# A graph network's message layers: attribute sums as two f32r products over split rows, the first layer's placed behind the graph convolution

## The chip, the cores and the metric

The kernel runs on one core of a Trainium2 chip. The metric is the device time of one execution in microseconds (us). TensorE (PE; its weight loads are PEld) multiplies, VectorE (DVE) and ScalarE (ACT) do arithmetic on rows, GpSimd (POOL) does some of it and issues gathers, SyncE (SP) issues most transfers.

## The reference, cut to what matters

512 nodes of 512 features and 8704 edges with 64 attributes each go through four blocks: attention, an edge network, a graph convolution with 16 hidden features, and three message layers. The change touches the last block (x here is a normalised node matrix h):

```
for i in range(3):
    msg = concat([x[src], edge_features]) @ Ws[i] + bs[i]      # Ws[i]: (512 + 64, 512)
    agg = segment_sum(msg, tgt)
    x = relu(layer_norm(x + agg, gammas[i], betas[i]))
```

Summing over edges commutes with the product: with C the count matrix (targets by sources), agg = (C x) Ws[i][:512] + A Ws[i][512:] + deg bs[i]. A is the sum of the attributes of a node's incoming edges (512 x 64), deg the number of them. A and deg are the same in all three layers.

## The kernel before, in words

Every engine runs its own program, in order; semaphores tie them. Nodes stand in four tiles of 128. A plain fp32 product runs on TensorE as two passes over its columns (two records in the profile). A matrix in f32r takes one pass at less precision; where fp32 precision is wanted, both factors are split into a high part (a copy rounded to f32r) and a low part (the rest), and three f32r products replace one: `split_product`, L741 to L743.

**Attribute sums.** The counting loop at the start leaves in `ea_sums` (L560) the transposed sums of the attributes' high halves (rows 0 to 63) and low halves (rows 64 to 127). Behind attention's output projection (`project`, L735) TensorE folds them (L918, L919: two fp32 products with an identity, 64 output rows, 512 columns) and adds deg as row 64 (L921: four fp32 products of a ones column with the four tiles of the transposed counts `CT`). ScalarE takes the 65 rows back into `ea_sums` (L599, the name `EAT`). In TensorE's program this block stands ahead of the transposes (L729) of the first layer norm's result, in ScalarE's program its copy stands ahead of the copies of those transposes (L492) and of the inverse deviations of tiles 2 and 3 (L479, L481), for which VectorE's second step of the norm (L1391) waits. Behind them comes the feed-forward part (first product again L735, from 209 us).

**Graph convolution.** Behind the edge blocks come the node update (L1017, L1088), a layer norm, and the small products (L1099 to L1141). L1141 is the last: four fp32 products, one for each tile, into banks 4 to 7. VectorE adds each to the residual (L1567, semaphore x3_ready), makes statistics; ScalarE makes h and its high part (L704), GpSimd the low part (L461, semaphore m_lo). While this goes on ScalarE makes the high parts of `CT` and of the message weights (L694, L687), GpSimd the low parts (L452, L445).

**Message layers.** A hardware loop on TensorE runs three times. First the aggregation: for each source tile c, four times three f32r products (48 in all, L741 to L743) into banks 0 to 3; tile c waits for m_lo. ScalarE and VectorE take the banks as `hT_hi` (L710) and `hT_lo` (L1579). Then for each target tile t: one fp32 product of `EAT` (65 rows) with the layer's attribute weights and bias `we_flat` (L1158, two passes), and 12 f32r products. VectorE normalises a tile when it is done (L1585, L1185, L1188, L1387, L1391), ScalarE makes h and its high part, GpSimd the low part; the next layer's aggregation of that tile waits for them. In the last layer VectorE adds a sixth step (L1600) and SP stores the tile. The attribute weights and biases are loaded by SP in six transfers at L321 and L322, when the node update has read the space they go to.

## Time and profile before

| | us |
|---|---|
| median of 3 runs | 805.03 (804.56 to 807.37) |
| profiled execution, its own time | 808.34 |
| its span | 806.6 |
| TensorE busy | 752.0 |
| VectorE busy | 611.0 |
| ScalarE busy | 425.8 |
| GpSimd busy | 285.3 |

Times in the trace count from the start of the span; 1.7 us of the execution's own time lie outside it. The profiled execution is 3.3 us above the median of the runs. A record of a matmul is longer than the distance to the next one, as matmuls are pipelined: distances between starts tell what each costs.

### The profile page before, as it was taken

To read this page: it belongs to the slowest core of one execution; us is meant where nothing else is said; L and a number is where in the kernel's file an instruction comes from. 1 tells how busy PE (TensorE), PEld (TensorE's weight loads), DVE (VectorE), ACT (ScalarE), POOL (GpSimd) and SP (SyncE) were. 2 spreads that over 40 slices of the span, in tenths; PEclk is the share of its full clock that TensorE was granted. 3 is DMA by queue.
4 is the path that set the end of the run, shared out by engine and by line. 5 is a ranking of instruction groups with operands and counts; after the bars stand their busy time and mean duration, and the time that the engine had idled before them with its cause. 6 is when DMAs were issued, how large, how long until landed. Compare 5 with 4: busy or idle time off the path is not lost.

```text
span 806.6 us, 13093 instructions
## 1 busy us (share of the span) xinstructions
PE 752.0 (93%) x3677; PEld 561.7 (70%) x3678; DVE 611.0 (76%) x1117; ACT 425.8 (53%) x841; POOL 285.3 (35%) x296
## 2 busy tenths in 40 slices
PE   6898888899899997999999999999999999779996
PEld 4666776563357445888888888888888744647774
DVE  7988778997546517899999999999999726545567
ACT  3443112341442206887888888878888524542340
POOL 2411301001230067666666666656650002262120
PEclk9999999999999998999999999999999999569999
DMA  9621405004100368876755555555560200000001
GB/s 239 212 93 65 139 1 193 16 1 144 27 0 1 130 163 209 193 179 165 174 117 123 117 123 123 122 113 121 123 120 7 79 1 20 1 1 1 0 0 52
DMA packets 41770, 74.83 MB, mean 93 GB/s; under 512 B 12771, under 2 KB 17275, under 8 KB 41358
## 3 DMA queue, kind: packets, MB, share of 16 engines
q0 software_dynamic: 18448, 46.33, 25.3%
q1 hardware_dynamic: 23294, 28.13, 11.1%
q8 instruction: 16, 0.26, 0.1%
q14 instruction: 12, 0.10, 0.0%
HBM read 66.85 MB, written 7.60 MB: 92 GB/s over the span
## 4 chain that ended last, share of the span: by engine, by line
PE 76%; DVE 14%; issue 3%; ACT 3%; POOL 1%; DMA 1%; DVEq 0%; ACTq 0%; SPq 0%; POOLq 0%
PE banks L735 9%; PE banks L1011 8%; PE banks L999 8%; PE banks L1000 8%; PE banks L998 8%; PE banks L741 4%; PE banks L742 4%; PE banks L743 4%; PE banks L976 4%; PE banks L764 2%; PE banks L1017 2%; PE banks L993 2%; PE banks L981 2%; PE banks L982 2%; DVE smx L1325 2%
## 5 line engine op out<-in xcount | busy, mean ns | idle before, releaser
L414 POOL DMA_INDIRECT WA<-dst_table,idx_now x68 | 114.0, 1676 | 20.7 <-issue 20.7
L999 PE MATMUL banks<-w_lo,h_hi 128*128 128x512 f32 x272 | 108.2, 398 | 0.0
L1000 PE MATMUL banks<-w_hi,h_lo 128*128 128x512 f32 x272 | 108.0, 397 | 0.0
L998 PE MATMUL banks<-w_hi,h_hi 128*128 128x512 f32 x272 | 107.7, 396 | 0.0
L405 POOL DMA_INDIRECT WA<-src_table,idx_now x68 | 72.8, 1070 | 36.7 <-POOL idx_now L401 26.3
L1011 PEld LDWEIGHTS banks<-oh,mB 128*128 128x128 f32 x600 | 77.4, 192 | 7.5 <-issue 1.5
L1011 PE MATMUL banks<-oh,mB 128*128 x600 | 74.2, 269 | 0.9 <-issue 0.9
L1462 DVE SCALAR_TENSOR_TENSOR mB<-uB,banks 128x512 f32<-128x512 f32 x68 | 46.8, 688 | 23.5 <-ACT uB L636 22.7
L634 ACT ACTIVATE uB<-uB 128x512 f32<-128x512 f32 x68 | 43.0, 633 | 33.2 <-DVE uB L1484 32.8
L1000 PEld LDWEIGHTS banks<-w_hi,h_lo 128*128 128x128 f32 x272 | 51.7, 190 | 12.0
L999 PEld LDWEIGHTS banks<-w_lo,h_hi 128*128 128x128 f32 x272 | 51.5, 189 | 11.8
L764 PE MATMUL banks<-oh_cnt,oh_src 128*128 128x512 f32 x136 | 49.9, 449 | 8.9 <-DVE oh_cnt L1216 8.7
L998 PEld LDWEIGHTS banks<-w_hi,h_hi 128*128 128x128 f32 x272 | 51.6, 190 | 9.3
L631 ACT ACTIVATE eA<-banks 128x512 f32<-128x512 f32 x66 | 39.5, 599 | 26.0 <-PE banks L982 25.1
L400 POOL COPY idx_now<-src_i 128x2 int32 (+1 forms) x34 | 13.9, 410 | 107.5 <-PE banks L982 52.7
L1484 DVE SCALAR_TENSOR_TENSOR uB<-eB 128x512 f32<-128x512 f32 x68 | 47.4, 698 | 2.3
L1458 DVE SCALAR_TENSOR_TENSOR uA<-eA 128x512 f32<-128x512 f32 x66 | 45.8, 693 | 3.6
L1477 DVE SCALAR_TENSOR_TENSOR mA<-uA,banks 128x512 f32<-128x512 f32 x66 | 45.3, 686 | 2.4 <-ACT uA L647 2.1
L976 PE MATMUL banks<-ident,WA 128*128 128x128 f32 x272 | 41.8, 277 | 5.3 <-DMA WA<-dst_table,idx_now 3.9
L1471 DVE TENSOR_TENSOR h_lo<-mA,h_hi 128x512 fp32r<-128x512 f32 x66 | 45.2, 685 | 0.0
L479 ACT ACTIVATE lnv<-bn_mv,eps_c 128x1 f32<-128x1 f32 x40 | 11.7, 292 | 62.6 <-DVE bn_mv L1188 62.6
L636 ACT ACTIVATE uB<-uB 128x512 f32<-128x512 f32 x68 | 43.0, 633 | 2.2
(274 smaller groups left out, 1802.0 us busy)
## 6 DMA issues: line engine op xcount, KB each, us to landing
WA<-in_L_gnn_W SPq DMA_DIRECT2D x6, 1024.0 KB, 6.9
eaT<-eaT_dram SPq DMA_DIRECT2D x34, 128.0 KB, 2.3
WA<-in_L_gnn_W POOLq DMA_DIRECT2D x4, 1024.0 KB, 10.5
eaT_dram<-eaT_out SPq DMA_DIRECT2D x3, 1280.0 KB, 4.5
WA<-in_L_gnn_Ws SPq DMA_DIRECT2D x3, 1024.0 KB, 5.6
WA<-in_edge_attr SPq DMA_DIRECT2D x2, 768.0 KB, 10.3
WA<-src_table,idx_now POOLq DMA_INDIRECT x68, 3.5
WA<-dst_table,idx_now POOLq DMA_INDIRECT x68, 4.8
```

The lines of the kernel that those rows point to most:

```text
L405: eng.indirect_dma_start(out=G[:, 2 * k + j, :], out_offset=None, in_=src_table, in_offset=bass.IndirectOffsetOnAxis(ap=idx_now[:, k, j:j ...
L414: eng.indirect_dma_start(out=G[:, 2 * k + j, :], out_offset=None, in_=dst_table, in_offset=bass.IndirectOffsetOnAxis(ap=idx_now[:, k, 2 + ...
L735: mm = eng.matmul(to, a, b, start=(j == 0), stop=(j == len(lhs) - 1))
L764: eng.matmul(bank[2 * (g % 2) + t][:, :], oh_src[:, q, t * P:(t + 1) * P], oh_cnt[:, q, :], start=first, stop=False, skip_group_check=True)
L976: eng.matmul(bank[p][:, (2 * c + j) * P:(2 * c + j + 1) * P], G[:, 2 * g + j, f], ident[:, :], is_transpose=True, start=(c == 0 and j == 0 ...
L998: eng.matmul(to, hi, w2_hi[:, c, :], start=False, stop=False)
L999: eng.matmul(to, hi, w2_lo[:, c, :], start=False, stop=False)
L1000: mm = eng.matmul(to, lo, w2_hi[:, c, :], start=False, stop=(c == NT - 1))
L1011: eng.matmul(bank[4 + t][:, ws(w)], mB[:, q, t * P:(t + 1) * P], oh[:, q, ws(w)], start=False, stop=False, skip_group_check=True)
L1458: eng.scalar_tensor_tensor(uA[:, p, :], eA[:, p, :], 2.0, eA[:, p, :], ALU.add, ALU.mult).then_inc(s["sqA"], 1)
L1462: eng.scalar_tensor_tensor(mB[:, q, :], uB[:, p, :], 1.0, bank[2 + p][:, :], ALU.subtract, ALU.mult, reverse0=True).then_inc(s["mishB"], 1)
L1484: eng.scalar_tensor_tensor(uB[:, 1 - p, :], eB[:, 1 - p, :], 2.0, eB[:, 1 - p, :], ALU.add, ALU.mult).then_inc(s["sqB"], 1)
```

## The change

The diff (most unchanged lines around the changes are left out):

```diff
--- before.py
+++ after.py
@@ -77,8 +77,10 @@
         CT = sb("CT", [P, NT, N])
-        ea_sums = sb("ea_sums", [P, N])
-        EAT = ea_sums[0:DE + 1, :]
+        with ExitStack() as a:
+            ea_sums = sb("ea_sums", [P, N], to=a)
+        ea_both = sb("ea_both", [P, N], f32r)
+        but_high = sb("but_high", [P, 1])
         deg = sb("deg", [P, NT])
@@ -99,6 +101,9 @@
             sums_c = sb("sums_c", [P, 4, N], i32, to=a)
+        with ExitStack() as a:
+            sb("w2_hi_below", [P, NT * D], to=a)
+            we_parts = sb("we_parts", [P, LAYERS, D], to=a)
         w2_hi = sb("w2_hi", [P, NT, D], f32r)
@@ -111,9 +116,13 @@
         G = WA[:, 0:2, :].rearrange("p s (j d) -> p (s j) d", d=D)
-        we_flat = WA[0:DE + 1, 3, :]
 
         CT_i = CT.bitcast(i32)
+        ea_deg = w1c_hi
+        we_raw = WA[:, 3, 0:LAYERS * D].rearrange("p (l d) -> p l d", d=D)
+        we_high = w2_hi[:, 0:LAYERS, :]
+        we_low = w2_lo[:, 0:LAYERS, :]
+        we_now = WA_r[:, 3, 0:LAYERS * D].rearrange("p (l d) -> p l d", d=D)
 
@@ -191,7 +200,7 @@
             s_ready s_masked s_max s_sub s_exp s_sum s_log s_rec att_ready av_done av_taken
-            eat_ready eat_taken hb_done wo_ready y1_ready y_scaled ff_hi ff_lo ff1_ready ff1_taken ff2_ready y2_ready
+            eat_ready eat_taken eat_low hb_done wo_ready y1_ready y_scaled ff_hi ff_lo ff1_ready ff1_taken ff2_ready y2_ready
             x1_ready
@@ -317,9 +326,14 @@
             eng.wait_ge(s["u_ready"], NT)
-            for l in range(LAYERS):
-                eng.dma_start(we_flat[0:DE, l * D:(l + 1) * D], ins["L3_gnn_Ws"][l, D:D + DE, :]).then_inc(s["we_in"], 16)
-                eng.dma_start(we_flat[DE:DE + 1, l * D:(l + 1) * D], ins["L3_gnn_bs"][l:l + 1, :]).then_inc(s["we_in"], 16)
+            attribute_weights = ins["L3_gnn_Ws"][:, D:D + DE, :].rearrange("l p d -> p l d")
+            for at in (0, DE):
+                eng.dma_start(we_raw[at:at + DE, :, :], attribute_weights).then_inc(s["we_in"], 16)
+            eng.wait_ge(s["consts"], 11)
+            eng.dma_start(we_parts[0:DE, :, :], attribute_weights).then_inc(s["we_in"], 16)
+            for at in (DE, DE + 1, DE + 32):
+                eng.dma_start(we_parts[at:at + 1, :, :], ins["L3_gnn_bs"].rearrange("(a l) d -> a l d", a=1)
+                              ).then_inc(s["we_in"], 16)
             for t in range(NT):
@@ -436,12 +450,14 @@
             gather_dst((2 * QUADS - 1) % 4, (2 * QUADS - 1) // 4)
+            eng.wait_ge(s["preB"], T)
+            eng.memset(we_parts[:, :, :], 0.0).then_inc(s["consts"], 1)
 
...
                     at = slice((NT * l + c) * D, (NT * l + c + 1) * D)
-                    eng.wait_ge(s["hi_done"], 3 * NT + FT + NT * (l + 1 if l else 0) + c + 1)
+                    eng.wait_ge(s["hi_done"], 3 * NT + FT + (0, 2 * NT, 3 * NT + 2)[l] + c + 1)
                     eng.tensor_tensor(wx_lo[:, at], wx_raw[:, at], wx_hi[:, at].bitcast(f32), ALU.subtract
@@ -596,7 +612,7 @@
                     eng.wait_ge(s["eat_ready"], 1)
-                    eng.activation(EAT[:, :], bank[6][0:DE + 1, :], ACT.Copy).then_inc(s["eat_taken"], 1)
+                    eng.activation(ea_both[:, :], bank[6][:, :], ACT.Copy).then_inc(s["eat_taken"], 1)
                 if t:
@@ -693,6 +709,13 @@
             high_weights(1)
+            eng.wait_ge(s["we_in"], 96)
+            eng.activation(we_high, we_raw, ACT.Copy).then_inc(s["hi_done"], 1)
+            eng.activation(ea_deg[0:DE, :], ea_both[0:DE, :].bitcast(f32), ACT.Copy).then_inc(s["eat_taken"], 1)
+            eng.wait_ge(s["eat_ready"], 2)
+            eng.activation(ea_deg[DE:P, :], bank[2][DE:P, :], ACT.Copy).then_inc(s["eat_taken"], 1)
+            eng.wait_ge(s["hi_done"], 3 * NT + FT + 3 * NT + 1)
+            eng.activation(we_now, we_parts[:, :, :], ACT.Copy).then_inc(s["hi_done"], 1)
             eng.wait_ge(s["a2_ready"], 1)
@@ -915,10 +938,10 @@
 
-            eng.matmul(bank[6][0:DE, :], ident[:, 0:DE], ea_sums[:, :], start=True, stop=False)
-            eng.matmul(bank[6][0:DE, :], ident[:, DE:P], ea_sums[:, :], start=False, stop=True)
-            for c in range(NT):
-                mm = eng.matmul(bank[6][DE:DE + 1, :], ones[:, 0:1], CT[:, c, :], start=(c == 0), stop=(c == NT - 1))
+            for half in (0, DE):
+                for at in (0, DE):
+                    mm = eng.matmul(bank[6][at:at + DE, :], ident[:, half:half + DE], ea_sums[:, :],
+                                    start=(half == 0), stop=(half == DE))
             mm.then_inc(s["eat_ready"], 1)
@@ -932,7 +955,7 @@
                         [hT[:, c, :] for c in range(NT)]).then_inc(s["ff1_ready"], 1)
-            eng.wait_ge(s["eat_taken"], 1)
+            eng.wait_ge(s["eat_low"], 1)
 
@@ -1091,6 +1114,10 @@
 
+            for t in range(NT):
+                mm = eng.matmul(bank[2][DE:P, t * P:(t + 1) * P], deg[:, t:t + 1].to_broadcast([P, DE]), ident[:, :],
+                                start=(t == 0), stop=(t == NT - 1), skip_group_check=True)
+            mm.then_inc(s["eat_ready"], 1)
             eng.wait_ge(s["l2_in"], 96)
@@ -1141,9 +1168,19 @@
 
+            def attributes(t, l):
+                at = slice(t * P, (t + 1) * P)
+                for sums, weights in ((ea_both, we_high), (ea_deg, we_low)):
+                    eng.matmul(bank[4 + t][:, :], sums[:, at], weights[:, bass.ds(l, 1), :].rearrange("p a d -> p (a d)"),
+                               start=sums is ea_both, stop=False)
+
+            eng.wait_ge(s["eat_low"], 3)
+            for t in range(NT):
+                eng.wait_ge(s["x3_ready"], t + 1)
+                attributes(t, 0)
             eng.wait_ge(s["lo_done"], 3 * NT + FT + 2 * NT)
-            eng.wait_ge(s["we_in"], 32 * LAYERS)
-            with eng.Fori(0, LAYERS) as l:
+
+            def message_layer(l, first=False):
                 for c in range(NT):
@@ -1155,7 +1192,8 @@
                     at = slice(t * P, (t + 1) * P)
-                    eng.matmul(bank[4 + t][:, :], EAT[:, at], we_flat[:, bass.ds(l * D, D)], start=True, stop=False)
+                    if not first:
+                        attributes(t, l)
                     for c in range(NT):
@@ -1163,6 +1201,10 @@
                     mm.then_inc(s["m_msg"], 1)
+
+            message_layer(0, first=True)
+            with eng.Fori(1, LAYERS) as l:
+                message_layer(l)
 
@@ -1378,6 +1420,7 @@
 
+            eng.tensor_scalar(but_high[:, :], ident[:, DE:DE + 1], ident[:, DE + 32:DE + 33], -1.0, ALU.add, ALU.add)
             eng.wait_ge(s["hT_ready"], NT)
@@ -1398,6 +1441,9 @@
                     affine(LN_A, t - 1, 0, brow[:, G1, :], brow[:, BE1, :], h).then_inc(s["h_ready"], 1)
+            eng.wait_ge(s["eat_taken"], 1)
+            eng.tensor_tensor(ea_both[DE:P, :], bank[6][DE:P, :], ea_both[DE:P, :].bitcast(f32), ALU.subtract
+                              ).then_inc(s["eat_low"], 1)
             plus_be2()
@@ -1560,6 +1606,12 @@
             eng.scalar_tensor_tensor(each, each, 0.0, by_tile, ALU.max, ALU.mult).then_inc(s["t2_done"], 1)
+            eng.wait_ge(s["eat_taken"], 3)
+            eng.tensor_tensor(ea_deg[DE + 32:P, :], bank[2][DE + 32:P, :], ea_deg[DE + 32:P, :].bitcast(f32), ALU.subtract
+                              ).then_inc(s["eat_low"], 1)
+            eng.wait_ge(s["hi_done"], 3 * NT + FT + 3 * NT + 2)
+            eng.scalar_tensor_tensor(we_low, we_now.bitcast(f32), but_high[:, 0:1], we_parts[:, :, :], ALU.mult, ALU.add
+                                     ).then_inc(s["eat_low"], 1)
             for t in range(NT + 1):
...
```

In words. The folding block now makes the 64 folded rows twice, in rows 0 to 63 and 64 to 127 of bank 6 (four fp32 products with 64 output rows each, no degree row). ScalarE rounds all 128 rows to f32r as `ea_both`; VectorE then replaces rows 64 to 127 by what the rounding left. So one f32r product with `ea_both` takes high and low rows of the sums against weights whose high part stands in both halves (`we_high`). The second, with `ea_deg` and `we_low`, takes the high sums (rows 0 to 63) against the weights' low part, and in rows 64 and up the degree against the bias and its rounding rest. The degree rows are made by four fp32 products with the identity into the upper half of bank 2, behind the node update. `we_parts` is zeroed by GpSimd once the edge blocks' second layer is through, and four of SP's transfers go into it and wait for that. ScalarE gets four copies (two of 1536 columns) ahead of its copy `a2` (L697), VectorE two operations behind the small vectors (L1562). `attributes` is called for the first layer behind L1141, as soon as L1567 has read the tile's bank; in the layers after it at the place of the old product. The loop runs twice, and the first layer stands written out ahead of it.

## Rows read from the trace of the kernel before

**Rows 1.** The page: the chain that ended last, shares of the span by engine.

```profile
PE 76%; DVE 14%; issue 3%; ACT 3%; POOL 1%; DMA 1%; DVEq 0%; ACTq 0%; SPq 0%; POOLq 0%
```

**Rows 2.** Timeline of TensorE, 188 to 206 us (start, length, engine, line, operation, count).

```profile
198.12 1.07 PE L918 MATMUL banks<-ea_sums,ident 128*64 128x512 f32 x2
...
199.99 3.59 PE L921 MATMUL banks<-CT,ones 128*1 128x512 f32 x8
...
203.51 1.09 PE L729 MATMUL banks<-ident,h 128*128 128x128 f32 x8
```

**Rows 3.** Timeline of all engines, 183 to 225 us; in brackets idle before and releaser.

```profile
205.38 0.75 DVE L1391 SCALAR_TENSOR_TENSOR h<-y,rstd,brow 128x512 f32<-128x512 f32 x1 [4.80 <-ACT rstd L481]
...
209.04 16.13 PE L735 MATMUL banks<-hT,WA 128*128 128x512 f32 x33 [0.75 <-ACT hT L492]
```

**Rows 4.** Timeline of TensorE, 176 to 187 us: fp32 products 128 and 64 columns wide.

```profile
177.56 2.75 PE L863 MATMUL banks<-hT,v 128*128 128x256 f32 x12
...
180.24 1.95 PE L871 MATMUL banks<-WA,v 128*64 128x256 f32 x16
```

**Rows 5.** Timeline of TensorE, VectorE and GpSimd, 712 to 734 us.

```profile
711.60 4.22 PE L1141 MATMUL banks<-l2w,a 128*128 128x512 f32 x6
...
717.14 0.75 DVE L1567 SCALAR_TENSOR_TENSOR xres<-banks,dinv,xres 128x512 f32<-128x512 f32 x1
...
717.33 1.28 POOL L461 TENSOR_TENSOR h_lo<-h,h_hi 128x512 fp32r<-128x512 f32 x1 [5.71 <-ACT h_hi L704]
...
718.66 0.80 PE L741 MATMUL banks<-WA_r,h_hi 128*128 128x512 f32 x1 [2.83 <-POOL h_lo L461]
```

**Rows 6.** Timeline of TensorE, 730 to 806 us: attribute products of three tiles.

```profile
732.73 1.02 PE L1158 MATMUL banks<-WA,ea_sums 65*128 x2
...
736.38 1.02 PE L1158 MATMUL banks<-WA,ea_sums 65*128 x2
...
784.27 1.02 PE L1158 MATMUL banks<-WA,ea_sums 65*128 x2
```

**Rows 7.** Timelines of VectorE and GpSimd, 716 to 762 us: a layer's first and last steps.

```profile
736.65 0.69 DVE L1585 TENSOR_TENSOR y<-banks,h 128x512 f32<-128x512 f32 x1 [2.41 <-PE banks L743]
...
753.41 1.31 POOL L461 TENSOR_TENSOR h_lo<-h,h_hi 128x512 fp32r<-128x512 f32 x1 [2.66 <-ACT h L718]
```

**Rows 8.** Timeline of VectorE, 756 to 806 us: last layer, first two tiles.

```profile
788.20 0.69 DVE L1585 TENSOR_TENSOR y<-banks,h 128x512 f32<-128x512 f32 x1 [2.41 <-PE banks L743]
...
792.12 0.68 DVE L1585 TENSOR_TENSOR y<-banks,h 128x512 f32<-128x512 f32 x1
```

**Rows 9.** Stretches of one us (PE, PEld, DVE, ACT, POOL; then granted clock).

```profile
718.00:719.00 1.00, 0.34 (x1) 0.34 (x2) 0.89 (x3) 0.97 (x3) 0.61 (x1) 0.50 0.00 0
...
724.00:725.00 1.00, 1.00 (x4) 0.81 (x3) 0.00 (x0) 0.29 (x1) 1.00 (x2) 0.59 0.00 0
```

**Rows 10.** Timeline of all engines, 685 to 712 us: what the added work stands in.

```profile
687.19 1.02 PE L729 MATMUL banks<-ident,h 128*128 128x128 f32 x4 [2.10 <-ACT h L486]
...
706.68 4.94 POOL L445 TENSOR_TENSOR WA_r<-WA,wx_hi 128x512 fp32r<-128x512 f32 x4 [2.61 <-DVE t L1562]
...
709.08 0.60 ACT L697 ACTIVATE a<-banks 128x512 f32<-128x512 f32 x1 [7.00 <-PE banks L1136]
...
711.85 0.75 DVE L1567 SCALAR_TENSOR_TENSOR xres<-banks,dinv,xres 128x512 f32<-128x512 f32 x1 [5.25 <-PE banks L1141]
```

**Rows 11.** GpSimd's zeroing of 512 columns; the edge blocks' last mask and scatter.

```profile
L370 POOL MEMSET l2w<- 128x512 f32 x1 | 0.5, 543 | 0.0
...
647.14 0.48 DVE L1464 TENSOR_SCALAR oh<-iota_n,dst_f 128x512 f32<-128x512 f32 x1
...
649.41 1.10 PE L1011 MATMUL banks<-oh,mB 128*128 x8 [0.89 <-issue]
```

**Rows 12.** The page: slow loads of 1 MB, us to landing; SP's first load at L321.

```profile
WA<-in_L_gnn_W POOLq DMA_DIRECT2D x4, 1024.0 KB, 10.5
...
670.52 0.56 SPq L321 DMA_DIRECT2D WA<-in_L_gnn_Ws  x1
```

## The prediction, written before the changed kernel was run

> **What bounds the kernel now.** I read the chain of waits first: three quarters of it lie on TensorE [rows 1], so a product taken out counts only where TensorE is what the next step waits for. Then I read the timelines of the three places that the change touches, engine by engine, for who waits for whom.
>
> At 198 us TensorE is the bound. The folding block starts at 198.12, its degree products at 199.99, and only at 203.51 do the transposes start [rows 2]. ScalarE's copy and all that follows it wait for the block: VectorE has stood idle for 4.80 us when it starts the norm's second step at 205.38, and the feed-forward part starts at 209.04, 5.53 us behind the transposes' start [rows 2, 3]. Nothing else is late here: the whole chain hangs on the block's end.
>
> In the message layers TensorE has no gap, but VectorE and GpSimd are close behind. TensorE takes 3.65 us for a target tile (732.73 to 736.38) and 25.77 us for a layer (784.27 less 732.73, halved) [rows 6]. From the end of a layer's first tile VectorE starts 0.27 us later (736.65) and GpSimd's fourth low part ends at 753.41 + 1.31 = 754.72, 18.07 us after that start [rows 6, 7]. In the last layer VectorE needs 3.92 us for a tile (788.20 to 792.12) [rows 8], more than TensorE's 3.65: behind its first tile, VectorE sets the end.
>
> Ahead of them, L1141 ends at 711.60 + 4.22 = 715.82, then TensorE stands for 2.83 us until GpSimd's low part ends at 717.33 + 1.28 = 718.61 [rows 5]. It resumes at a granted clock of 0.50, which is 1.2 GHz, and is back at 2.4 GHz only late in the stretch that begins at 724 (0.59 over it) [rows 9].
>
> **Part 1, the folding block.** Now it lasts 203.51 - 198.12 = 5.39 us. Eight passes of 512 columns took 3.52 us, 0.44 each [rows 2]. The new block has eight passes too (four fp32 products), with 64 output rows, alternating between lower and upper half. The nearest rows for that are attention's: 16 passes 64 wide, alternating in the same way, in 1.95 us (0.122 each), against 12 passes 128 wide of the same length in 2.75 us (0.229 each) [rows 4]. So neighbours overlap, at 0.53 of the price. The block takes 8 x 0.44 x 0.53 = 1.87 us and saves 3.52; without overlap it takes 3.52 and saves 1.87. I take the first. The Trainium skill (TensorE: Matmul & The Clock Gate, Part 3, Packing small matmuls) speaks against it: weight loads overlap products in flight only where the row groups differ, and here all are the same. That is the first rival. VectorE's subtraction behind the norm (about 0.7 us, as its 512-wide steps in rows 7) stands ahead of additions that nothing wants before the first feed-forward result; cost nothing. `but_high` is one column: nothing.
>
> **Part 2, the products in the layers.** An f32r product costs (3.65 - 0.88) / 12 = 0.231 us, the old fp32 one 0.88 [rows 2, 6]. A tile takes 12 x 0.231 = 2.77 us in the first layer and 2.77 + 0.46 = 3.23 in the others. On TensorE alone that is 4 x 0.88 + 8 x 0.42 = 6.9 us. But it is not all on the path:
> First tile of the first layer: 0.88 saved.
> From there to the second layer's first tile: TensorE alone would need 3 x 2.77 + 48 x 0.231 + 3.23 = 22.6 us. The other engines' chain needs 0.27 + 18.07, a semaphore of 0.05 (718.61 to 718.66), the last 12 products of the aggregation (2.77) and the tile (3.23): 24.39. That rules: 25.77 - 24.39 = 1.38 saved, and TensorE gets a new wait for the fourth m_lo.
> From there to the third layer's first tile: TensorE alone 24.0, the chain 24.39 again: 1.38 saved.
> Last layer, tiles 2 to 4: VectorE's 3.92 a tile hides them: nothing.
> Sum 3.64 us; some 3.3 us of TensorE's saving go into waiting. Were the chain shorter than I read it, at most 0.4 more would come out of the third layer.
>
> **Part 3, the gap and the clock.** The attribute products of tiles 1 to 3 follow L1141 at once (715.82 to 717.2), tile 4's wait for L1567 at 717.14 + 0.75 = 717.89 and end at 718.4 at full clock, 718.8 at half [rows 5]: at worst 0.2 us past m_lo. The 2.83 us of idling shrink to under 1 us in two pieces. The aggregation now takes 732.73 - 718.66 = 14.07 us, at full clock 48 x 0.231 = 11.09 [rows 5, 6]: 2.98 are lost to the half clock. If TensorE comes in from L1141 at full clock and is no longer idle, it stays there. The bounds are 0 and 2.98. The later low parts are in time for the faster pace: GpSimd needs 1.28 us for one [rows 5], TensorE 2.77 for a group. I take 2.98 for the profiled execution and 2.0 for the median, as the clock need not fall as badly in every execution before, nor hold in each one after.
>
> **Part 4, what is added.** Degree products: four small fp32 products in the 2.10 us in which TensorE waits for h (687.19, where four transposes take 1.02) [rows 10]. ScalarE: 2 x 3 x 0.60 + 2 x 0.60 = 4.8 us of copies in an idle time of 7.00; uncovered, they would cost their length [rows 10]. VectorE: 0.7, and about 3 x 0.75 for `we_low`, 3 us in an idle time of 5.25 [rows 10]. GpSimd's zeroing: 3 x 0.543 = 1.63 us [rows 11]. It starts when the edge blocks' last second layer is through, beside VectorE's last steps. The last mask ends at 647.14 + 0.48 = 647.62, while TensorE is occupied with itself until 649.41 - 0.89 = 648.52: a slack of 0.90 [rows 11]. Between no delay and 1.63 less 0.90, I take 0.2. The Trainium skill (SBUF - State Buffer, Who interferes with whom) has GpSimd and a two-port VectorE operation lock each other out for a whole instruction; by it the cost would be the upper end, 0.7. SP's wait for the zeroing is long met when it issues the loads.
>
> **Sum.** Against the execution's own 808.34 us: 3.52 + 3.64 + 2.98 - 0.2 = 9.9, so 798.4. Its own time is 3.3 above the median of 805.03; against that, 3.52 + 3.64 + 2.0 - 0.2 = 9.0, so 796.1 us.
>
> **Rivals.**
> The halves don't overlap: 1.65 less, 797.7. Against it the rows of the same form; for it, that both halves stream the same matrix. 0.12.
> The half clock stays: TensorE enters the aggregation at 1.2 GHz anyway, as after a gap not quite closed: 798.1. For it, that the clock was back in the last part of L1141 only and could be lost again. 0.16. Both together: 799.7, 0.06.
> VectorE's `we_low` is held by GpSimd's four subtractions from 706.68 to 711.62 [rows 10]; then it ends at 713.9, and L1567 starts 2.0 late: 798.1. 0.03.
> The change doesn't do what it says: two f32r products cost what the fp32 one did. Then Part 2 gives 0.88 + 0.96 + 0 = 1.8 and the sum 797.9. Against it, 0.231 a product. 0.03.
> Slower: ScalarE's first copy waits for six loads, three of them now of 384 KB, ahead of `a2`. From a landing at 709.08 - 4.8 = 704.3 each us is paid, and past 713.3 the kernel is slower. SP issues from 670.52; six loads one after another at the slow row's 10.5 us [rows 12] land at 733.5: 29 us late, 825. Transfers that overlap, of a third of that size, make it unlikely. 0.02.
>
> **How the numbers follow.** The forecast has 0.58, the rivals 0.42. What a measurement of this kernel can tell from no change is about 0.5%, 4.0 us: the border is 801.0. All but the last case lie below it; half of the two rivals together, whose other terms may fall short too, I count as the same. Faster 0.95, same 0.03, slower 0.02. The range: downward the forecast with 2.98 instead of 2.0 for the clock, 0.4 from Part 2, and the feed-forward part's half clock gone by luck (33 passes in 16.13 instead of 33 x 0.44 = 14.5, 1.6) [rows 3]: 793.1. Upward both rivals together and the zeroing's 0.5: 800.2. So 793.1 to 800.2.
>
> **What would show it.** The transposes start 1.9 us behind the folding block's start and the feed-forward part 5.5 us later. L1141's successor is an f32r product in its bank, the aggregation starts within 0.2 us of m_lo at a granted clock of 1.00 and takes 11.1 us. TensorE waits for GpSimd's m_lo before the fourth group of the second layer's aggregation (some 1.5 us) and a little before that of the third; first attribute products of layers two and three stand 24.4 us apart. The last four tiles stay 3.92 us apart. Wrong would be a `a2` copy that starts later than its bank is ready, or a clock of 0.50 in the first aggregation.

## The result and the profile after

| | us |
|---|---|
| before, median of 5 runs | 805.03 (804.56 to 807.37) |
| after, median of 5 runs | 800.33 (797.73 to 801.95) |
| ratio after to before | 0.9929, 95% interval 0.9904 to 0.9955 |
| profiled execution, own time / span, before | 808.34 / 806.6 |
| profiled execution, own time / span, after | 800.37 / 798.8 |

Two more runs of the kernel before were made beside those of the changed one; its median stayed the same. The change makes the kernel faster by 0.7%. The forecast was 796.1 us; the median of 800.33 lies 0.1 above the upper end of its range, the 799.3 that the ratio gives lies inside it. Of the forecast gain of 9.0 us the medians show 4.7, the ratio 5.7 (3.6 to 7.7).

**The page after**: first line, then the busy time of each engine, then the chain that ended last. TensorE is busy for 9.8 us less, and its share of the chain has gone from 76% to 74% [rows 1], VectorE's from 14% to 17%.

```profile
span 798.8 us, 13098 instructions
PE 742.2 (93%) x3681; PEld 558.6 (70%) x3682; DVE 617.5 (77%) x1121; ACT 430.1 (54%) x845; POOL 290.7 (36%) x297
PE 74%; DVE 17%; ACT 4%; issue 3%; DMA 1%; POOL 0%; DVEq 0%; ACTq 0%; SPq 0%; POOLq 0%
```

**Folding block**, timeline of all engines after, 197 to 208 us (start, length, engine, line, operation, count; in brackets idle before and releaser).

```profile
198.41 1.94 PE L943 MATMUL banks<-ea_sums,ident 128*64 128x512 f32 x8
...
200.28 1.09 PE L752 MATMUL banks<-ident,h 128*128 128x128 f32 x8
200.39 0.60 ACT L615 ACTIVATE ea_both<-banks 128x512 fp32r<-128x512 f32 x1 [6.48 <-PE banks L943]
...
202.15 0.75 DVE L1434 SCALAR_TENSOR_TENSOR h<-y,rstd,brow 128x512 f32<-128x512 f32 x1 [1.29 <-ACT rstd L497]
...
204.38 0.69 DVE L1445 TENSOR_TENSOR ea_both<-banks,ea_both 64x512 fp32r<-64x512 f32 x1
...
205.81 2.54 PE L758 MATMUL banks<-hT,WA 128*128 128x512 f32 x3 [0.75 <-ACT hT L508]
```

From the block's first start to the first transpose it is 1.87 us, where it was 5.39 [rows 2]. VectorE waits for the inverse deviations 1.29 us instead of 4.80, and the feed-forward part starts 3.23 us earlier [rows 3], although the block itself starts 0.29 later. L1445, the added subtraction, delays nothing: TensorE has long gone on when it ends.

**End of the edge blocks**, timeline of all engines after, 637 to 651 us, and two stretches of one us (PE, PEld, DVE, ACT, POOL; granted clock).

```profile
639.10 1.59 POOL L454 MEMSET we_parts<- 128x1536 f32 x1 [42.71 <-PE banks L1023]
...
639.70 1.27 DVE L1527 TENSOR_SCALAR eB<-eB 128x512 f32<-128x512 f32 x1 [0.32 <-ACT eB L667]
...
643.06 0.69 DVE L1508 SCALAR_TENSOR_TENSOR mB<-uB,banks 128x512 f32<-128x512 f32 x1 [1.36 <-ACT uB L652]
643.67 0.48 DVE L1510 TENSOR_SCALAR oh<-iota_n,dst_f 128x512 f32<-128x512 f32 x1
645.90 1.21 PEld L1034 LDWEIGHTS banks<-oh,mB 128*128 128x128 f32 x8 [1.83 <-issue]
645.90 1.39 PE L1034 MATMUL banks<-oh,mB 128*128 x8 [1.70 <-issue]
...
647.23 1.88 PE L772 MATMUL banks<-zrow 1*128 1x512 bf16 x4
```

```profile
645.00:646.00 1.00, 0.10 (x1) 0.10 (x1) 0.00 (x0) 0.00 (x0) 0.00 (x0) 1.00 0.00 0
...
647.00:648.00 1.00, 1.00 (x4) 0.38 (x4) 0.00 (x0) 0.00 (x0) 0.00 (x0) 0.50 0.00 0
```

The zeroing takes 1.59 us and VectorE's `TENSOR_SCALAR` beside it 1.27; it ends at 640.97, just behind the zeroing at 640.69. TensorE then stands idle for 1.70 us ahead of the last scatter products, where it was 0.89 [rows 11], and the closing products behind them run at a granted clock of 0.50, which is 1.2 GHz.

**Behind the graph convolution**, timelines after of TensorE, ScalarE and VectorE, 682 to 718 us.

```profile
682.69 1.09 PE L1118 MATMUL banks<-ident,deg 128*64 128x128 f32 x8
...
702.30 1.48 ACT L718 ACTIVATE WA_r<-we_parts 128x1536 fp32r<-128x1536 f32 x1
707.11 0.60 ACT L720 ACTIVATE a<-banks 128x512 f32<-128x512 f32 x1 [3.34 <-PE banks L1163]
...
705.39 2.21 DVE L1613 SCALAR_TENSOR_TENSOR w_lo<-WA_r,but_high,we_parts 128x1536 fp32r<-128x1536 f32 x1
709.88 0.75 DVE L1619 SCALAR_TENSOR_TENSOR xres<-banks,dinv,xres 128x512 f32<-128x512 f32 x1 [2.28 <-PE banks L1168]
...
712.70 0.79 PE L1174 MATMUL banks<-w_hi,ea_both 128*128 128x512 f32 x1
...
715.98 0.50 PE L1174 MATMUL banks<-w_hi,ea_both 128*128 128x512 f32 x1 [1.06 <-DVE xres L1619]
...
716.78 0.47 PE L764 MATMUL banks<-WA_r,h_hi 128*128 128x512 f32 x1
```

ScalarE is idle for 3.34 us between its four added copies and `a2`, VectorE for 2.28 between `we_low` (L1613) and L1619: both are covered. The gap of 2.83 us [rows 5] is broken up, and the aggregation starts at full clock.

One thing in this stretch does come later than before. VectorE starts on the sum of the small aggregation (L1601 after, L1555 before) after an idle time of 3.01 us instead of 2.65; the first row is from the timeline after, the second from that of before.

```profile
703.63 0.23 DVE L1601 TENSOR_TENSOR t<-banks,t 128x64 f32<-128x64 f32 x1 [3.01 <-PE banks L1138]
...
705.60 0.23 DVE L1555 TENSOR_TENSOR t<-banks,t 128x64 f32<-128x64 f32 x1 [2.65 <-PE banks L1111]
```

TensorE's next products wait for this chain, for 1.52 us instead of 1.16, so the 0.36 goes through to all that follows.

**Message layers**, timelines after of VectorE, TensorE and GpSimd, 727 to 785 us: the first step of each layer, the norm's first affine step (L1430: less the mean, times the gain), GpSimd's fourth low part with the product that waits for it, and one pair of attribute products.

```profile
731.08 0.69 DVE L1637 TENSOR_TENSOR y<-banks,h 128x512 f32<-128x512 f32 x1 [1.55 <-PE banks L766]
...
736.26 1.52 DVE L1430 SCALAR_TENSOR_TENSOR y<-y,bn_mv,WA 128x512 f32<-128x512 f32 x1
...
755.52 0.69 DVE L1637 TENSOR_TENSOR y<-banks,h 128x512 f32<-128x512 f32 x1 [1.98 <-PE banks L766]
...
779.97 0.69 DVE L1637 TENSOR_TENSOR y<-banks,h 128x512 f32<-128x512 f32 x1 [2.01 <-PE banks L766]
783.89 0.68 DVE L1637 TENSOR_TENSOR y<-banks,h 128x512 f32<-128x512 f32 x1
```

```profile
747.81 1.27 POOL L477 TENSOR_TENSOR h_lo<-h,h_hi 128x512 fp32r<-128x512 f32 x1 [2.66 <-ACT h L741]
```

```profile
749.13 0.50 PE L764 MATMUL banks<-WA_r,h_hi 128*128 128x512 f32 x1 [0.88 <-POOL h_lo L477]
...
752.02 0.40 PE L1174 MATMUL banks<-w_hi,ea_both 128*128 x1
...
752.48 0.40 PE L764 MATMUL banks<-wx_hi,hT_hi 128*128 x1
```

The layers start 24.44 and 24.45 us apart, as worked out from the other engines' chain (24.39). The fourth low part ends at 749.08, 18.00 us behind the layer's first step, and TensorE, which had a gap nowhere here before, waits for it for 0.88 us, and for 0.26 for the third. A pair of attribute products costs 0.46. The last tiles are still 3.92 us apart.

The table sets the profiled executions against the forecast for them. The first column names what is measured.

| from, to | forecast | before | after | difference |
|---|---|---|---|---|
| folding block to the transposes | -3.52 | 5.39 | 1.87 | -3.52 |
| last but one `mB` of the edge blocks to the first copy of their sums | +0.2 | 8.89 | 10.84 | +1.95 |
| first low part of h to the first copy of the aggregation | -2.98 | 13.50 | 10.76 | -2.74 |
| that copy to the first layer's first step | -0.88 | 5.82 | 4.96 | -0.86 |
| first layer's first step to the second's | -1.38 | 25.78 | 24.44 | -1.34 |
| second layer's to the third's | -1.38 | 25.77 | 24.45 | -1.32 |

These sum to -7.83, the spans differ by 7.8. The stretches between the rows differ too, and cancel: 1.09 us less from the feed-forward part's start to the edge loop's end, 0.40 more between the edge blocks and the first low part of h (0.36 of it the step at L1601), 0.44 more behind VectorE's last step, 0.29 more ahead of the folding block. The profiled execution of before lies above all five of its runs and that of after among its five, so the 8.0 us between their own times became 4.7 between the medians. The experiments say which of the terms belong to every execution.

### The profile page after: what moved, and what is told of

Same layout as the page of the kernel before. It is cut to its first block, busy times and chain, and to the rows that moved or that the text cites. A ratio compares the mean times of both kernels' runs of the same rounds, so it can differ in the third digit from the quotient of the medians.

```text
span 798.8 us, 13098 instructions
## 1 busy us (share of the span) xinstructions
PE 742.2 (93%) x3681; PEld 558.6 (70%) x3682; DVE 617.5 (77%) x1121; ACT 430.1 (54%) x845; POOL 290.7 (36%) x297
## 4 chain that ended last, share of the span: by engine, by line
PE 74%; DVE 17%; ACT 4%; issue 3%; DMA 1%; POOL 0%; DVEq 0%; ACTq 0%; SPq 0%; POOLq 0%
PE banks L758 9%; PE banks L1034 8%; PE banks L1023 8%; PE banks L1022 8%; PE banks L1021 8%; PE banks L999 4%; PE banks L764 4%; PE banks L766 3%; PE banks L765 3%; PE banks L787 2%; PE banks L1040 2%; PE banks L1016 2%; PE banks L1005 2%; PE banks L1004 2%; DVE bn_st L1227 2%
## 5 line engine op out<-in xcount | busy, mean ns | idle before, releaser
L414 POOL COPY idx_now<-src_i 128x2 int32 (+1 forms) x34 | 16.2, 476 | 104.1 <-DMA src_table<-y 51.4
```

## Experiments

Each ratio is to the kernel before, taken in the same series of runs, with its 95% interval.

**1. The zeroing.** My theory after the result: it is the zeroing that costs more than 0.2. This kernel is the changed one with one wait moved, so that GpSimd zeroes when the edge blocks' sums are complete.

```diff
-            eng.wait_ge(s["preB"], T)
+            eng.wait_ge(s["agg_ready"], 1)
             eng.memset(we_parts[:, :, :], 0.0).then_inc(s["consts"], 1)
```

> The changed kernel, with GpSimd's zeroing moved behind the end of the edge blocks (agg_ready), where VectorE waits for the node update. Theory: the zeroing holds VectorE's step at L1527 (1.27 us instead of 0.42) and so the last scatter and all behind it: the step is back at 0.42, TensorE's wait ahead of the last scatter falls from 1.70 to about 0.89 us, and from the last mask on everything comes 0.8 us earlier than in the changed kernel; own time of the profiled execution about 799.5, ratio to the kernel before about 0.992. Rival: the step was long for another reason (ScalarE, or the first touch of something): 1.27 and 1.70 stay.

797.30 us (796.11 to 803.95), ratio 0.9918 (0.9887 to 0.9948). Timeline of VectorE and TensorE of this kernel, 637 to 645 us:

```profile
637.97 0.43 DVE L1527 TENSOR_SCALAR eB<-eB 128x512 f32<-128x512 f32 x1 [0.32 <-ACT eB L667]
...
640.48 0.69 DVE L1508 SCALAR_TENSOR_TENSOR mB<-uB,banks 128x512 f32<-128x512 f32 x1 [1.36 <-ACT uB L652]
...
643.32 1.10 PE L1034 MATMUL banks<-oh,mB 128*128 x8 [0.85 <-issue]
644.36 1.03 PE L772 MATMUL banks<-zrow 1*128 1x512 bf16 x4
```

`TENSOR_SCALAR` takes 0.43 again, the last `mB` comes 3.92 us behind the one before it instead of 4.76, and the stretch of the table's second row lasts 8.86. The last scatter products start 2.84 us behind the last `mB` here and in the changed kernel alike (643.32 less 640.48, 645.90 less 643.06). So TensorE's 0.89 [rows 11] was no slack: it is part of a distance behind VectorE's last `mB` and mask that stays, and a later mask moves it whole. In all fourteen traces of this study TensorE starts 1.75 to 1.79 us behind the mask's end. The difference of the two ratios (0.0011) is well inside the intervals; that the zeroing costs time is shown by the traces, how much of it reaches the median only roughly.

**2. The move.** The changed kernel with the first layer's products back at their old place.

```diff
-            for t in range(NT):
-                eng.wait_ge(s["x3_ready"], t + 1)
-                attributes(t, 0)
...
-                    if not first:
-                        attributes(t, l)
+                    attributes(t, l)
```

> The changed kernel, with the first layer's attribute products back inside the layer, ahead of each tile's others. Theory of the clock (the idle time ahead of the first aggregation costs the half clock): TensorE stands for some 2.8 us ahead of the first m_lo, starts the aggregation at a granted clock of 0.50 in most executions and takes about 14 us for it instead of 11.2; with the 0.47 of the first tile the time is 3.2 us above the changed kernel. Rival (only the products' own length counts, the clock falls in few executions): 0.5 us above it, aggregation 11.2 to 12.

799.46 us (798.17 to 802.76), ratio 0.9938 (0.9917 to 0.9959): no difference from the changed kernel that the intervals could tell, where the theory had 3.2 us. Timeline of TensorE, 705 to 730 us:

```profile
715.57 0.47 PE L764 MATMUL banks<-WA_r,h_hi 128*128 128x512 f32 x1 [3.40 <-POOL h_lo L477]
```

TensorE stands idle for 3.40 us ahead of the aggregation, and still the granted clock is 1.00 in every us from 711 to 718; the stretch of the table's third row lasts 10.75. In this execution the rival was right on the clock.

**3. Filling the gap alone.** The kernel before, with eight f32r products that nobody reads in the gap, paced by L1567.

```diff
+            for t in range(NT):
+                eng.wait_ge(s["x3_ready"], t + 1)
+                for j in range(2):
+                    eng.matmul(bank[2][:, :], w2_hi[:, j, 0:P], w2_hi[:, 2 + j, :], start=True, stop=True)
```

> The kernel before, with eight f32r products into a free bank in the gap ahead of the first aggregation, paced as the moved ones are (two for each x3_ready); their result is not used. Theory: the aggregation runs at a granted clock of 1.00 and takes 11.2 us instead of 14.07; against the kernel before the median gains what the half clock costs there on average: 2 to 3 us (ratio 0.9965 to 0.9975). Rival: the kernel before runs that stage at full clock in many of its executions, and the profiled one was an unlucky draw: ratio 0.999 to 1.000.

804.19 us (801.29 to 810.1), ratio 0.9991 (0.9973 to 1.0009): 0.7 us less, with 1.5 either way, which is what the rival had. Its aggregation took 10.71 us. The 2.0 that I took for the median is at the edge of what this allows.

**4. The same kernel, profiled again.** Two more profiled executions of the kernel before, unchanged, to see whether the gap costs the clock each time.

> The kernel before, unchanged, for another look at the gap ahead of the first aggregation. Theory (the half clock of the first profile was a draw): the aggregation from the first m_lo to the first copy of its banks takes 10.7 us in some looks and 12 to 13.5 in others. Rival: 13.5 in each.

> The kernel before, unchanged, a third look: as the second. The span of the edge blocks' tail (next to last message to the first copy of the sums) is 8.9 us in each, as nothing but GpSimd's zeroing touches it.

810.47 and 803.54 us. Timelines of TensorE at the aggregation's start and one stretch of one us behind it: the first pair of rows is from the execution of 810.47 us,

```profile
720.88 0.79 PE L741 MATMUL banks<-WA_r,h_hi 128*128 128x512 f32 x1 [2.98 <-POOL h_lo L461]
...
722.00:723.00 1.00, 1.00 (x4) 0.80 (x3) 0.64 (x1) 0.97 (x3) 0.63 (x1) 0.50 0.00 0
```

the second from that of 803.54 us.

```profile
716.54 0.50 PE L741 MATMUL banks<-WA_r,h_hi 128*128 128x512 f32 x1 [3.10 <-POOL h_lo L461]
...
717.00:718.00 1.00, 1.00 (x6) 0.82 (x5) 0.60 (x1) 0.97 (x3) 0.98 (x1) 1.00 0.00 0
```

One kernel, one gap: behind 2.98 us of idling the clock is 0.50, behind 3.10 it is 1.00. The stretch lasted 13.40 and 10.69 us. In the five traces of kernels that keep the gap (before three times, the second experiment, and the ninth below with 11.98) it lasted 13.50, 13.40, 11.98, 10.75 and 10.69; in the nine traces of kernels with products in it (after among them) 10.71 to 10.78. Nine of nine at full clock against two of five speak for it that the products hold the clock; what they save is a draw: 1.3 us on the mean of five, 0 to 2.8 in one.

For the edge blocks' tail 8.9 us was expected each time. It lasted 8.88 and 9.71: in the execution of 803.54 us the closing products, from 647.13 on, met the half clock without any zeroing.

```profile
647.00:648.00 1.00, 1.00 (x5) 0.37 (x5) 0.00 (x0) 0.00 (x0) 0.00 (x0) 0.54 0.00 0
```

**5. What sets a layer's 24.4 us.** Six more f32r products (1.39 us on TensorE) in the second tile of the first layer of the changed kernel.

```diff
+                    if first and t == 1:
+                        for j in range(6):
+                            eng.matmul(bank[j % 4][:, :], hT_hi[:, j % 4, 0:P], wx_hi[:, 0:D], start=True, stop=True)
```

> The changed kernel with six more f32r products (1.4 us of TensorE) in the first layer's second tile, into banks whose content is no longer wanted. Theory (VectorE and GpSimd set the stretch from the first layer's first tile to the second layer's): the first y of layer two stands 24.4 us behind that of layer one, as in the changed kernel; TensorE's wait for the fourth m_lo shrinks instead; time unchanged. Rival (TensorE sets it): 25.8 us, and 1.4 us more in all.

800.59 us (797.16 to 805.07), ratio 0.9957 (0.9934 to 0.9981). Timeline of VectorE, first steps of the first two layers:

```profile
729.64 0.69 DVE L1640 TENSOR_TENSOR y<-banks,h 128x512 f32<-128x512 f32 x1 [1.51 <-PE banks L766]
733.78 0.69 DVE L1640 TENSOR_TENSOR y<-banks,h 128x512 f32<-128x512 f32 x1 [0.61 <-PE banks L766]
...
754.12 0.69 DVE L1640 TENSOR_TENSOR y<-banks,h 128x512 f32<-128x512 f32 x1 [1.98 <-PE banks L766]
```

The second tile comes 4.14 us behind the first instead of 3.44, and the layer still takes 24.48: TensorE's extra work is free, the other engines' chain sets the layer. TensorE's wait for the fourth low part shrinks from 0.88 to 0.19.

```profile
747.72 0.50 PE L764 MATMUL banks<-WA_r,h_hi 128*128 128x512 f32 x1 [0.19 <-POOL h_lo L477]
```

The runs alone could not have told this: the ratio lies 0.0028 above that of the changed kernel, and the two intervals overlap. This kernel has the zeroing too. Its timeline of TensorE, 645 to 648 us:

```profile
645.70 1.10 PE L1034 MATMUL banks<-oh,mB 128*128 x8 [1.70 <-issue]
646.73 1.03 PE L772 MATMUL banks<-zrow 1*128 1x512 bf16 x4
```

TensorE is idle for 1.70 us as in the changed kernel, but what follows runs at full clock, and the stretch of the table's second row is 9.71 us long. That splits the 1.95 of that row into 0.85, by which the zeroing holds VectorE in every trace, and 1.1 that the half clock added in that execution.

**6. The chain made shorter.** In the changed kernel the norm's first affine step (L1430) takes 1.52 us beside GpSimd's low part, 0.75 without. Here VectorE keeps y in its bank of PSUM until that step is done, so that L1430 has one operand of 512 columns in SBUF instead of two. (`via`, a new argument of `affine`, is where its first step writes.)

```diff
-                eng.tensor_tensor(y[:, t, :], bank[4 + t][:, :], h[:, t, :], ALU.add).then_inc(s["m_y"], 1)
+                eng.tensor_tensor(bank[4 + t][:, :], bank[4 + t][:, :], h[:, t, :], ALU.add).then_inc(s["m_y"], 1)
...
-                statistics(LN_L3, y, t, NT * l)
+                statistics(LN_L3, banks[:, 4:8, :], t, NT * l)
...
-                       NT * l).then_inc(s["m_shifted"], 1)
+                       NT * l, src=banks[:, 4:8, :], via=banks[:, 4:8, :]).then_inc(s["m_shifted"], 1)
```

> The changed kernel, with the message layers' normalisation kept in the tile's own PSUM bank (sum, statistics, first affine step) so that VectorE's first affine step has one operand in SBUF beside PSUM's and does not wait for GpSimd's low part. Theory (the chain VectorE - ScalarE - GpSimd sets the layer, TensorE waits in it): the 1.3 to 1.5 us long first affine steps fall to 0.75, the chain from a layer's first y to its fourth m_lo falls from 18.0 to about 16.5 us, the layer from 24.4 to 24.1 (TensorE's own) and the stretch from the first layer's first tile to the second's from 24.4 to about 23: 1.5 to 2 us less than the changed kernel. Rival (TensorE sets the layer already): y to m_lo shorter, time unchanged.

796.55 us (794.91 to 798.62), ratio 0.9892 (0.9871 to 0.9912). Timeline of VectorE, 731 to 778 us:

```profile
731.20 0.70 DVE L1637 TENSOR_TENSOR banks<-banks,h 128x512 f32<-128x512 f32 x1 [1.55 <-PE banks L766]
...
736.41 0.76 DVE L1430 SCALAR_TENSOR_TENSOR banks<-banks,bn_mv,WA 128x512 f32<-128x512 f32 x1
...
753.98 0.70 DVE L1637 TENSOR_TENSOR banks<-banks,h 128x512 f32<-128x512 f32 x1 [1.98 <-PE banks L766]
```

L1430 takes 0.76 in every tile, though GpSimd's low part still runs beside it. The first layer falls to 22.78 us, close to the 22.6 that I worked out for TensorE alone; the second only to 24.16, where TensorE alone needs 24.0. That is the other side of the fifth experiment: in the first layer it was the chain and nothing else. The Trainium skill (SBUF - State Buffer, Who interferes with whom) states that a VectorE instruction with two SBUF inputs contends with a GpSimd instruction that reads SBUF, and one with at most one SBUF input, outside the two-port modes, does not; 1.52 against 0.76 agrees.

**7. Both edits of the first and sixth experiment.**

> The changed kernel with both repairs: zeroing behind the edge blocks, and the layers' normalisation in PSUM. Theory: the two savings lie in different stages and add up, 2 us from the zeroing and 2 us from the chain: ratio to the kernel before 0.987 to 0.989, profiled span about 794 to 795. Rival (one of them was a draw of the clock): no better than the better one alone, ratio 0.990 or above.

795.22 us (794.06 to 797.41), ratio 0.9884 (0.9858 to 0.9911). This is the lowest median of the study; its layers last 22.77 and 24.17 us and its edge blocks end in 8.86, so in the trace both savings are there. That they add up in the runs is not shown: 0.9884 against the 0.9892 of the sixth experiment is 0.6 us, well within the intervals.

**8. Why the folding block is short.** I had taken the overlap from attention's products, which alternate between the halves. Three edits of the changed kernel. The first issues both products for the lower half (four passes) and then both for the upper:

```diff
-            for half in (0, DE):
-                for at in (0, DE):
+            for at in (0, DE):
+                for half in (0, DE):
```

> The changed kernel with the folding block's four products in another order: both for the lower rows, then both for the upper ones, instead of alternating. Theory (neighbours in different column halves overlap, neighbours in the same don't): only the middle pair overlaps, the eight passes take about 3.1 to 3.5 us instead of 1.87, and the transposes start that much later. Rival (the 64-wide products are short by themselves, whatever stands beside them): 1.87 us stays.

The second sends all four products to the lower half, in the order of the first, so the later two overwrite the result of the earlier.

```diff
-            for half in (0, DE):
-                for at in (0, DE):
-                    mm = eng.matmul(bank[6][at:at + DE, :], ident[:, half:half + DE], ea_sums[:, :],
+            for at in (0, DE):
+                for half in (0, DE):
+                    mm = eng.matmul(bank[6][0:DE, :], ident[:, half:half + DE], ea_sums[:, :],
```

> The changed kernel with all four folding products in the lower column half (rows 64 and up of the folded sums, and so their rounding rests, are not computed: that is left out). Theory (each column half of TensorE takes its own products, four passes each at 0.44 us, side by side; in one half they stand in line): the eight passes take 3.5 us. Rival (64-wide products of this form are short by themselves): 1.87 us, as in both orders measured so far.

Timelines of TensorE from 198 us: the first kernel,

```profile
198.80 1.94 PE L943 MATMUL banks<-ea_sums,ident 128*64 128x512 f32 x8
200.67 1.09 PE L752 MATMUL banks<-ident,h 128*128 128x128 f32 x8
```

and the second.

```profile
198.80 3.65 PE L943 MATMUL banks<-ea_sums,ident 128*64 128x512 f32 x8
202.38 1.09 PE L752 MATMUL banks<-ident,h 128*128 128x128 f32 x8
```

Their executions took 797.93 and 801.36 us, one of each, so only the block's own rows tell. With the halves one after the other in the program the block still takes 1.87 us; with one half alone 3.58. The kernel before had shown the price of one half already: its two folding products, four passes in the lower half, took 1.87 [rows 2]. The overlap is shown, the reason that I gave for it is not: neighbours need not alternate. In both orders the passes start in four pairs, 0.43 to 0.48 us apart. In one half none is paired, so a pair must be one pass of each half; the records do not name the half. The prediction held a rule of the Trainium skill (TensorE: Matmul & The Clock Gate, Part 3, Packing small matmuls) against the overlap. That rule is on weight loads: they overlap products in flight only where the row groups differ. On the products the same section's table has three matmuls in three column groups run 2.38 times as fast. Two halves at 1.87 against 3.58, 1.9 times as fast, agree with the table; the rule on loads was no argument against it.

The third puts the four degree products back behind the block, into a bank that nobody reads.

```diff
+            for c in range(NT):
+                mm = eng.matmul(bank[7][0:1, :], ones[:, 0:1], CT[:, c, :], start=(c == 0), stop=(c == NT - 1))
```

> The changed kernel with the four degree products of the kernel before put back behind the folding block (into a spare bank, their result is not used). Theory: the norm's tail and the feed-forward part hang on the block's end: the block lasts 1.9 + 3.5 us, ScalarE's copy, VectorE's second step and the first feed-forward product come 3.5 us later, the median 3.5 us above the changed kernel (ratio to before about 0.997). Rival (part of the block was free): less than 2 us.

802.83 us (800.86 to 808.0), ratio 0.9990 (0.9965 to 1.0015), where about 0.997 was expected. The block lasts 5.39 us again, and of the whole change nothing is left that a measurement could tell.

**9. The folding block alone.** The kernel before, with only the new block.

```diff
-            eng.matmul(bank[6][0:DE, :], ident[:, 0:DE], ea_sums[:, :], start=True, stop=False)
-            eng.matmul(bank[6][0:DE, :], ident[:, DE:P], ea_sums[:, :], start=False, stop=True)
-            for c in range(NT):
-                mm = eng.matmul(bank[6][DE:DE + 1, :], ones[:, 0:1], CT[:, c, :], start=(c == 0), stop=(c == NT - 1))
+            for half in (0, DE):
+                for at in (0, DE):
+                    mm = eng.matmul(bank[6][at:at + DE, :], ident[:, half:half + DE], ea_sums[:, :],
+                                    start=(half == 0), stop=(half == DE))
```

> The kernel before with the new folding block alone (four 64-wide products, no degree row: row 64 of the sums then holds a folded attribute sum instead of the degree, so the bias is weighted wrongly; that is left out). Theory: the block's whole saving reaches the end: transposes 1.9 us behind the block's start, first feed-forward result 3.5 us earlier, ratio to the kernel before 0.9955 to 0.9965. Rival (it is given back later): above 0.998.

800.48 us (799.25 to 802.8), ratio 0.9939 (0.9914 to 0.9963), a gain of 4.9 us (3.0 to 6.9) where the block's rows give 3.5. With 0.9990 from the kernel just above this says the same from both sides: the folding block carries most of what the change gains. More than its 3.5 us is not shown by either, as both intervals hold that value.

## Why the prediction was right or wrong

**Part 1, the folding block: the size is right, the reason half right.** 1.87 us, a gain of 3.52 in the trace, passed on whole to the norm and the feed-forward part. The first rival (no overlap) fell. But the eighth experiment shows that it is the two column halves that run beside each other, in both orders of issue that were tried. And the rule of the Trainium skill that the prediction set against the overlap is one on weight loads; the table of the same section is on the overlap's side.

**Part 2, the products in the layers: the sizes and the chain are right.** 0.86, 1.34 and 1.32 us were measured for 0.88, 1.38 and 1.38. The new wait for the fourth low part is there, at 0.88 us for the "some 1.5" forecast, and experiments 5 and 6 show from both sides that VectorE and GpSimd set the first layer: more work on TensorE was free, less on VectorE was not.

**Part 3, the gap and the clock: the mechanism is right, the size is not.** The products close the gap and the aggregation runs at full clock. The step that failed is "I take 2.98 for the profiled execution and 2.0 for the median". 2.74 were measured in the profile, but that execution of the kernel before was one of two in five that had drawn the half clock for more than six us; two others drew none. Over the five traces it cost 1.3 on the mean, and filling the gap alone gained 0.7 (with 1.5 either way). One trace gives the cost of an event, not how often it happens.

**Part 4, what is added: one term was wrong and two were missing.** The degree products are covered, as written, and so are the four copies ahead of `a2` and `we_low` ahead of L1619. The step that failed is "a slack of 0.90", and with it the 0.2 for the zeroing. The zeroing delays VectorE by 0.85 (4.76 less 3.92), and all of that reaches TensorE: its idling there, labelled "issue", doesn't shrink when the mask comes later, but grows from 0.85 to 1.70. The stretch lasts 9.71 to 11.42 us in seven traces with the zeroing at its place (10.59 on the mean); in seven without it, 8.86 to 8.89 six times and 9.71 once (8.99 on the mean). That is 1.6 us instead of 0.2. Of it 0.85 is in every trace with the zeroing. The rest is the half clock in the closing products: five of seven had it behind the longer idling, one of seven behind the shorter, which suggests that the longer idling brings it on and does not prove it. The Trainium skill's rule that I named there (SBUF - State Buffer, Who interferes with whom) is borne out, with VectorE's 0.43 grown to 1.27; the 0.7 that I worked out by it was too low as well, by the same false slack.

Two terms stand nowhere in the prediction. The nine traces of kernels with the change all have VectorE's idle time of 3.01 us ahead of L1601, the five of kernels without it 2.65: 0.36 us. And the span ends 3.04 to 3.17 us behind VectorE's last step in the nine, 2.64 to 2.69 in the five: 0.44 us, in SP's wait for the last store (2.1 us for 1.7). Some 0.2 of that comes back outside the span, which is 1.5 to 1.6 us of the profiled executions' own time in the nine and 1.7 to 1.9 in the five. No run isolates either cause.

**The rivals.** No trace of a kernel with products in the gap had the half clock in its aggregation. A pair of f32r products costs 0.46 and not 0.88. `we_low` took 2.21 us beside GpSimd's subtractions and the loads came in time, so neither delayed L1619 or `a2`.

**The sum.** With the sizes measured it is 3.52 + 3.52 + 0.7 - 1.6 = 6.1 us, against 5.7 (3.6 to 7.7) by the ratio. Of the 2.8 us by which the forecast sum is larger, 1.3 were the clock, 1.4 the zeroing and 0.1 the layers. The two missing terms, 0.36 and 0.44 less the 0.2, bring 6.1 down to 5.5. Between that and the 4.7 of the medians lies the scatter of the runs: both medians come from five, and the kernel before gave medians from 803.55 to 805.13 in the later series. A stretch that the change hardly touches scatters as well: from the feed-forward part's start to the edge blocks' first message (`mB`) the fourteen traces have 108.3 to 111.4 us.

**Left open.** Why TensorE starts the last scatter products 1.75 us behind the end of VectorE's mask (644.15 to 645.90 after, 641.57 to 643.32 in the first experiment) was not tried. Nor were the causes of the two missing terms, nor what decides whether the clock falls in a gap of three us.

## What to carry to other kernels

An idle time of a consumer is slack only if it ends with something other than the producer that you are about to delay; one labelled "issue" behind a handshake can be a fixed distance, and then every delay goes through it. Price a half clock by several traces of the same kernel, since a single trace shows one draw. Compare the stretches that the change should not touch as well: two of them cost 0.8 us here. A fill that GpSimd does "beside" VectorE is put where VectorE waits anyway: one changed wait did that here.

## What the runs showed of the hardware that was not expected

- Eight fp32 passes of 512 columns with 64 output rows take 1.87 us spread over the two column halves, in either order of issue, against 3.58 in one half.
- Behind the same gap TensorE's granted clock was 0.50 in one execution (2.98 us of idling) and 1.00 in another (3.10 us), and 1.00 behind 3.40 us in the kernel of the second experiment.
- TensorE's last scatter products started 1.75 to 1.79 us behind the end of VectorE's mask in all fourteen traces, whether TensorE's idle time there was 0.85 or 1.70 us.
- Keeping one operand in PSUM shortens a VectorE step beside a GpSimd subtraction from 1.52 to 0.76 us; over two layers that gave 1.95 us in the trace.
